# The order of a paired step's weight splits and mixes, with two weight sums of each pair moved to accumulating transfers

**Profile.** How to read it: one execution, slowest core, us unless ns; L and a number is a source line. 1 busy time by engine, 2 the same in 40 slices (tenths; PEclk the granted TensorE clock), 3 DMA queues, 4 the chain that set the end, 5 groups by cost and what they waited for, 6 DMA issues and landing times.

```text
span 1978.9 us, 26352 instructions
## 1 busy us (share of the span) xinstructions
PE 1968.0 (99%) x9272; PEld 1624.1 (82%) x9272; DVE 1425.0 (72%) x1462; ACT 738.8 (37%) x1024; POOL 170.8 (9%) x152
## 2 busy tenths in 40 slices
PE   9999999999999999999999999999999999999999
PEld 7878878888888888888878788788888888888887
DVE  6488988899656765667555888898996666556564
ACT  3333233335533233333434233323355333433333
POOL 5630000000030002122033000000000000000000
PEclk9999999999999999999999999999999999999999
DMA  6543423322342324343244323334223323232321
GB/s 228 172 155 109 132 94 130 128 96 90 107 154 96 117 97 149 106 149 118 96 146 133 133 95 128 102 117 136 97 80 101 125 88 128 96 117 96 117 96 43
DMA packets 68534, 232.36 MB, mean 117 GB/s; under 512 B 9332, under 2 KB 10748, under 8 KB 68456
## 3 DMA queue, kind: packets, MB, share of 16 engines
q1 hardware_dynamic: 60520, 210.16, 32.1%
q0 software_dynamic: 7488, 20.98, 3.3%
q10 hardware_dynamic: 448, 0.24, 0.0%
HBM read 230.27 MB, written 1.08 MB: 117 GB/s over the span
## 4 chain that ended last, share of the span: by engine, by line
PE 97%; DVE 2%; issue 1%; DMA 0%; ACT 0%; POOL 0%; DVEq 0%
PE main L452 27%; PE main L454 27%; PE main L453 27%; PE top L583 5%; PE top L452 3%; PE top L454 3%; PE top L453 3%; PE gps L505 1%; PE gps L517 1%; DVE w_lo L1173 0%; DVE act_lo L1185 0%; DMA eo_sh<-in_tbl,idx 0%; DVE eo_b L1291 0%; PE gps L492 0%; DVE x_mix_a L1484 0%
## 5 line engine op out<-in xcount | busy, mean ns | idle before, releaser
L452 PE MATMUL main<-act_hi,w_hi 128*128 128x512 f32 (+1 forms) x2408 | 937.8, 389 | 4.9 <-DVE w_lo L1173 4.9
L453 PE MATMUL main<-act_lo,w_hi 128*128 128x512 f32 (+1 forms) x2408 | 936.1, 389 | 0.0
L454 PE MATMUL main<-act_hi,w_lo 128*128 128x512 f32 (+1 forms) x2408 | 936.0, 389 | 0.0
L780 ACT ACTIVATE w_hi<-raw 128x1024 fp32r<-128x1024 f32 x336 | 354.4, 1055 | 1117.5 <-PE main L454 1012.4
L1173 DVE TENSOR_TENSOR w_lo<-raw,w_hi 128x1024 fp32r<-128x1024 f32 x336 | 408.8, 1217 | 480.2 <-ACT w_hi L780 478.6
L452 PEld LDWEIGHTS main<-act_hi,w_hi 128*128 128x128 f32 x2408 | 452.0, 188 | 107.8 <-issue 12.9
L454 PEld LDWEIGHTS main<-act_hi,w_lo 128*128 128x128 f32 x2408 | 452.1, 188 | 93.3
L453 PEld LDWEIGHTS main<-act_lo,w_hi 128*128 128x128 f32 x2408 | 452.1, 188 | 93.2
L1298 DVE TENSOR_TENSOR slots<-slots,prod 128x1024 f32<-128x1024 f32 (+2 forms) x202 | 245.1, 1213 | 6.0
L443 POOL DMA_INDIRECT slots<-in_tbl,idx x144 | 165.8, 1151 | 892.8 <-DVE act_lo L1185 604.9
L1185 DVE TENSOR_TENSOR act_lo<-slots,act_hi 128x512 fp32r<-128x512 f32 x216 | 132.9, 688 | 0.5 <-ACT act_hi L1004 0.3
(11 more groups left out here) (129 smaller groups left out, 1004.0 us busy)
## 6 DMA issues: line engine op xcount, KB each, us to landing
raw<-in_w SPq DMA_DIRECT2D x304, 512.0 KB, 3.4
gate_b<-tasks_dram SPq DMA_DIRECT2D x32, 512.0 KB, 5.0
raw<-in_w_top SPq DMA_DIRECT2D x32, 512.0 KB, 3.4
raw<-in_w_first SPq DMA_DIRECT2D x16, 512.0 KB, 3.8
gate_b<-tasks_dram SPq DMA_DIRECT2D x16, 256.0 KB, 5.2
slots<-in_tbl,idx POOLq DMA_INDIRECT x144, 3.2
gate_b<-gates_dram SPq DMA_DIRECT2D x2, 512.0 KB, 3.9
raw<-in_w_top SPq DMA_DIRECT2D x4, 256.0 KB, 2.5
```

The costliest lines, as they stand in the source:

```text
L452: nc.tensor.matmul(dst, lhs_hi, rhs_hi, start=start, stop=False)
L453: nc.tensor.matmul(dst, lhs_hi, rhs_lo, start=False, stop=False)
L454: return nc.tensor.matmul(dst, lhs_lo, rhs_hi, start=False, stop=stop)
L780: nc.scalar.activation(w_hi[0:parts, slot, 0:cols], raw[0:parts, rawslot, 0:cols], ACT.Copy)\
```

**Old kernel.**

| | before |
|---|---|
| time, median of 3 runs (us) | 1980.54 (1980.31 to 1980.63) |
| profiled execution: its time, its span (us) | 1980.96, 1978.9 |
| TensorE matmul busy (PE) | 1968.0 us, 99% |
| VectorE busy (DVE) | 1425.0 us, 72% |
| ScalarE busy (ACT) | 738.8 us, 37% |
| GpSimd busy (POOL) | 170.8 us, 9% |
| granted TensorE clock | 9 in all 40 slices (nine tenths or more) |
| software queue (GpSimd's transfers) | 20.98 MB, 3.3% of 16 engines |

**Task.**

```python
e = jnp.stack([tbl_0[ids[:, 0]], ..., tbl_4[ids[:, 4]]], axis=1)

def _ple_layer(x, W, b, Gw, Gb, Gsw=None, Gsb=None):
    xe = x[:, EXPERT_IN_IDX, :]
    eo = jax.nn.relu(jnp.einsum('bed,edh->beh', xe, W) + b)
    gates = jax.nn.softmax(jnp.einsum('btd,tdk->btk', x[:, :T, :], Gw) + Gb, axis=-1)
    task_out = jnp.einsum('btk,btkh->bth', gates, eo[:, SEL, :])
    if Gsw is None:
        return task_out
    gs = jax.nn.softmax(x[:, T, :] @ Gsw + Gsb, axis=-1)
    shared_out = jnp.einsum('be,beh->bh', gs, eo)
    return jnp.concatenate([task_out, shared_out[:, None, :]], axis=1)

z = _ple_layer(_ple_layer(e, W0, b0, G0w, G0b, Gs0w, Gs0b), W1, b1, G1w, G1b)
h = jnp.concatenate([z.reshape(1024, -1), dense_ctx], axis=1)
h = jnp.maximum(h @ W_top1 + b_top1, 0.0)
h = jnp.maximum(h @ W_top2 + b_top2, 0.0)
y = h @ W_top3
```

**Modification.** Six things change in the paired step. In VectorE's order, the low part of unit 2 is made after the first two leftover gating operations instead of after all of them, and that of unit 3 after two mixes and one rest. The four mixes are made in another order: `MIX1` first, `MIX3` and `MIX4` last. The sums `a21+a22` and `a11+a21` leave VectorE: GpSimd's queue copies `a21` to `w_sum`, waits for that, adds `a22` to it with an accumulating transfer, and adds `a11` to `a21` with another. VectorE's sum `a11+a21+a22` of the next pair is issued once, and waits for both transfers. The waits of ScalarE and TensorE follow the new counts. The evacuations of the pairs now raise the counter of plain evacuations one pair at a time, in place of one instruction at the end.

```diff
 PRODUCTS, RING = 7, 4
 COLS, QUART = N // 2, KT // 2 * P
-CHAIN_ACT, CHAIN_DVE, SUMS = 5, 2, 4
+CHAIN_ACT, CHAIN_DVE, SUMS = 4, 2, 2
 IDX = NBT + (ROWSETS * HALVES - NBT) * Q4
...
         mix_tmp = (prod[:, :, :], eo_b[:, 0:2, :])

-        MIX3, MIX1, MIX2, MIX4 = mixed(x_mix_a, 0), mixed(x_mix_a, 1), mixed(x_mix_b, 0), mixed(x_mix_b, 1)
+        MIX1, MIX2, MIX3, MIX4 = mixed(x_mix_a, 1), mixed(x_mix_a, 0), mixed(x_mix_b, 1), mixed(x_mix_b, 0)
         MOVING = (X11, MIX1, MIX2, X21, MIX3, X22, MIX4)
...
             return w_sum[:, :] if i == 1 else raw_quad(off, n, (0, None, 0, 1, 2, 1, 3)[i])

-        def sums_before(h, g):
+        def sum_ready(h, g):

             n, i = divmod(g, PRODUCTS)
-            return (h * PAIRED + n) * SUMS + {1: 1, 2: 3, 4: 2, 5: 4}.get(i, 0)
+            m = h * PAIRED + n
+            return {1: (sum_q1, 16 * (m + 1)), 2: (quad_sum, SUMS * m + 1), 4: (sum_q3, 16 * (m + 1)),
+                    5: (quad_sum, SUMS * m + 2)}.get(i)

...
                       1: [U_T1N + 2 * (STEP + MT1) + u for u in (0, 3, 6, 9)],
                       2: [later + u for u in (1, 3, 5, 7)], 3: [later + u for u in (9, 10, 12, 13)]})
+            def early_sums(h):
+
+                U = places(h)[1] + U_SH1
+                off = U % RAW
+                for n in range(PAIRED):
+                    m, u = h * PAIRED + n, PLAIN + 2 * n
+                    a11, _, a21, a22 = (raw_quad(off, n, q) for q in range(4))
+                    if m:
+                        pool.wait_ge(quad_lo, (m - 1) * (PRODUCTS - 1) + 2)
+                        pool.wait_ge(quad_sum, SUMS * (m - 1) + 1)
+                    for c in range(2):
+                        pool.wait_ge(raw_in[(off + u + c) % RAW], (U // RAW + (off + u + c) // RAW) * 16 + 16)
+                    pool.dma_start(w_sum[:, :], a21).then_inc(sum_begun, 16)
+                    pool.wait_ge(sum_begun, 16 * (m + 1))
+                    pool.dma_start(w_sum[:, :], a22, accum_op=ALU.add).then_inc(sum_q1, 16)
+                    pool.dma_start(a21, a11, accum_op=ALU.add).then_inc(sum_q3, 16)
+
             for h in range(HALVES):
+                if h:
+                    early_sums(0)
                 for t in X_ORDER[h]:
...
                                 x_rows(t)[:, at:at + D // Q4], None, tables[t].rearrange("v (q n) -> (v q) n", q=Q4),
                                 bass.IndirectOffsetOnAxis(ap=idx[:, c:c + 1], axis=0)).then_inc(x_in[bt], 16)
+            early_sums(1)

...
                 strips(1, U + 1, range(3, KT))

-            def product(h, U, g):
+            def product(h, U, E, g):

                 n, i = divmod(g, PRODUCTS)
                 m = h * PAIRED + n
                 pe.wait_ge(*quad_ready(h, U, g, quad_hi, hi_split))
                 pe.wait_ge(*quad_ready(h, U, g, quad_lo, lo_split))
                 if i == 0 and n >= 2:
-                    pe.wait_ge(chained, CHAIN_ACT * (m - 1))
+                    pe.wait_ge(evac_done, E + PLAIN + 2 * (n - 1))
                 if i == 1:
                     if n:
                         pe.wait_ge(chained, CHAIN_ACT * (m - 1) + 4)
                     else:
-                        pe.wait_ge(mix_lo, 4 * h + 2)
+                        pe.wait_ge(mix_lo, 4 * h + 1)
                 if i == 2:
                     pe.wait_ge(chained, CHAIN_ACT * m + 1)
                     if n == 0:
-                        pe.wait_ge(mix_lo, 4 * h + 3)
+                        pe.wait_ge(mix_lo, 4 * h + 2)
                 if i == 4:
                     pe.wait_ge(chained, CHAIN_ACT * m + 3)
+                    if n == 0:
+                        pe.wait_ge(mix_lo, 4 * h + 3)
                 if i == 6:
...
                 expert(1, U + 3, E + 3, between=open_bank)
                 for g in range(PAIRED * PRODUCTS):
-                    product(h, U, g)
+                    product(h, U, E, g)
                 task_logits(J, mixed_by)
...
                     if i != 3:
                         return
-                    pe.wait_ge(chained, CHAIN_ACT * PAIRED * (h + 1))
-                    pe.wait_ge(joined, CHAIN_DVE * PAIRED * (h + 1))
                     pe.wait_ge(dense_rdy, 2 * (h + 1))
...
                 else:
                     act.wait_ge(*done_product(h, U, g - RING))
-                act.wait_ge(quad_sum, sums_before(h, g))
+                if sum_ready(h, g):
+                    act.wait_ge(*sum_ready(h, g))
                 ins = nc.scalar.activation(ring(w_hi, g), quad_source(off, g), ACT.Copy)
...
                     evacuate(main[u % 2][:, :], eo_sh[:, u, :], bias1[:, u:u + 1])

+                def mix_hi_of(dst, tmp, sums):
+
+                    act.wait_ge(mix_sum, 4 * h + sums)
+                    mix_part(dst, tmp)
+
                 act.wait_ge(unit_done, U + 1)
                 split_hi(0, (off + 2) % RAW, V + (off + 2) // RAW)
                 act.wait_ge(*waits)
                 out_of(0)
-                for i, dst in enumerate((MIX3, MIX1)):
-                    act.wait_ge(mix_sum, 4 * h + i + 1)
-                    mix_part(dst, mix_tmp[i])
+                mix_hi_of(MIX1, mix_tmp[0], 1)
                 act.wait_ge(unit_done, U + 2)
                 split_hi(1, (off + 3) % RAW, V + (off + 3) // RAW)
                 out_of(1)
-                for i, dst in enumerate((MIX2, MIX4)):
-                    act.wait_ge(mix_sum, 4 * h + i + 3)
-                    mix_part(dst, mix_tmp[i])
+                mix_hi_of(MIX2, mix_tmp[1], 2)
                 out_of(2)
                 pair_raw(U, off, 0)
-                for g in range(2):
-                    quad(h, U, off, g)
+                quad(h, U, off, 0)
+                mix_hi_of(MIX3, mix_tmp[1], 4)
+                quad(h, U, off, 1)
+                mix_hi_of(MIX4, mix_tmp[0], 4)
                 out_of(3)
...
                             act.wait_ge(*done_product(h, U, g))
                         if i == 0:
-                            if n:
-                                act.wait_ge(joined, CHAIN_DVE * m)
                             nc.scalar.activation(B, A, ACT.Copy).then_inc(chained, 1)
...
                             nc.scalar.activation(eo_sh[:, u, 0:COLS], A, ACT.Relu, bias=b0).then_inc(chained, 1)
                         if i == 6:
+                            act.wait_ge(joined, CHAIN_DVE * (m + 1))
                             nc.scalar.activation(eo_sh[:, u + 1, 0:COLS], B, ACT.Relu, bias=b1, scale=-1.0)\
-                                .then_inc(chained, 1)
+                                .then_inc(evac_done, 2)
                         if g + RING < PAIRED * PRODUCTS:
                             if i == 3:
                                 pair_raw(U, off, n + 1)
                             quad(h, U, off, g + RING)
-                act.wait_ge(chained, CHAIN_ACT * PAIRED * (h + 1))
-                act.wait_ge(joined, CHAIN_DVE * PAIRED * (h + 1))
-                nc.scalar.activation(warm[:, 1:2], warm[:, 0:1], ACT.Copy).then_inc(evac_done, 2 * PAIRED)
                 split_hi(0, (off + DENSE_HOST) % RAW, V + (off + DENSE_HOST) // RAW)
...
             def quad_sum_of(h, off, n, which):

-                first = (h * PAIRED + n) * SUMS
-                a11, a12, a21, a22 = (raw_quad(off, n, q) for q in range(4))
-                dst, x, y, needs = {"21+22": (w_sum[:, :], a21, a22, 0), "11+21": (a21, a11, a21, 1),
-                                    "11+21+22": (a11, a11, w_sum[:, :], 2), "all": (a12, a12, a11, 3)}[which]
-                if needs:
-                    dve.wait_ge(quad_sum, first + needs)
-                nc.vector.tensor_tensor(dst, x, y, ALU.add).then_inc(quad_sum, 1)
-
-            def quads_read(h, n, i):
-
-                dve.wait_ge(quad_lo, (h * PAIRED + n) * (PRODUCTS - 1) + i + 1)
-
-            def sums_in_front(h, U, off, n, i):
-
-                if i == 1:
-                    if n:
-                        quads_read(h, n - 1, 1)
-                    u = PLAIN + 2 * n
-                    for c in range(2):
-                        dve.wait_ge(raw_in[(off + u + c) % RAW], (U // RAW + (off + u + c) // RAW) * 16 + 16)
-                    quad_sum_of(h, off, n, "21+22")
-                if i == 2:
-                    quad_sum_of(h, off, n, "11+21")
-                if i == 3:
-                    quads_read(h, n, 0)
-                    quad_sum_of(h, off, n, "11+21+22")
-                if i == 4:
-                    quads_read(h, n, 3)
-                    quad_sum_of(h, off, n, "all")
+                m = h * PAIRED + n
+                a11, a12, _, _ = (raw_quad(off, n, q) for q in range(4))
+                if which == 2:
+                    dve.wait_ge(quad_lo, m * (PRODUCTS - 1) + 1)
+                    dve.wait_ge(sum_q1, 16 * (m + 1))
+                    dve.wait_ge(sum_q3, 16 * (m + 1))
+                    nc.vector.tensor_tensor(a11, a11, w_sum[:, :], ALU.add).then_inc(quad_sum, 1)
+                else:
```

(49 more changed lines are left out.)

**Forecast.** TensorE, busy for 99% of the span, was taken to bound the kernel. Winning 2 us in each half, 4 us in all, less some tenths in the first pair, made 3.5 us net and 1977.0 us, range 1975.6 to 1983.0 us.

**Outcome.** Change in run time: +0.76%.

The changed kernel took 1993.98 us (median of 5 runs, 1993.13 to 2001.07) against 1980.57 us before: a ratio of 1.0076, 95% interval 1.0064 to 1.0088.

The account below looks back on a forecast made before the run.

Parts of the forecast that it names:

- only 4.9 us of waits could be won: Paired step, both halves: four TensorE waits for low parts of units 2 and 3, 4.9 us, 0.25% at most.
- the new order wins about 2 us in each half: Paired step: earlier low parts of units 2 and 3 cut TensorE's waits, 4 us in all, 3.5 us net.
- the one at unit 3: TensorE's wait for unit 3's low part, made some 2 us earlier: 0.4 us of waiting was estimated to remain.
- the chain of copy, addition and second addition fits: GpSimd's three transfers in each pair: 7.3 us, to end within the 8.7 us a pair leaves.
- the slack of 1.4 us: Transfers of each pair: time left over beside the chain, called thin but taken to hold.
- Its length, 7.3 us: Transfers of each pair: two landings of 3.2 us and one issue of 0.95 us more, read from the gathers.
- Its budget, 8.7 us: A pair's 10.08 us less about 1.4 us of VectorE work for the third sum and next low part.
- The collision: Weight loads run beside the transfer chain in the pairs; named as making the slack thin, given no size.
- The slower side named in the prediction: Chain of about 10 us: four later pairs per half wait 1.3 us, about 1987 us; chance of over 0.2% slower 0.23.

**Why the prediction was wrong.**

The forecast was 1977.0 us within 1975.6 to 1983.0 us; the changed kernel took 1993.98 us.

**The main cause.** VectorE's sum `a11+a21+a22` for the next pair (the third sum below) waits for two accumulating transfers of 256 KB, and these share the DMA engines with the weight loads of the next pair. In pair 2 of the first half (pairs counted from 0) the chain of copy and two additions took 11.28 us, VectorE waited 5.99 us for the last addition, and TensorE 3.71 us for the low part behind it. In the profiled run, 12.5 us of such waits and 6.6 us of longer matmul time at a lower clock stand against 2.9 us won. With the weight loads of units 8 to 15 cut to an eighth, and the transfers untouched, the kernel took 1978.02 us instead of 1993.98, the chain took 8.0 to 8.8 us in pairs 1 to 4, and in its profile TensorE had no wait inside the pairs. With the same order of work and the two moved sums back on VectorE it took 1980.25 us. So the loss belongs to the transfers, and to their meeting with the loads.

**That TensorE bounds the kernel, and that only 4.9 us of waits could be won,** held: nothing measured was below the 1975.6 us that this leaves.

**That the new order wins about 2 us in each half,** by earlier low parts of units 2 and 3 (the third and fourth weight slab of the step), was too much. In the profile the wait at unit 2 vanished; the one at unit 3 stayed at 0.98 us where 0.4 had been estimated. Unit 3's low part came 1.7 us earlier instead of 2: the low part of unit 2 had to wait 0.43 us for ScalarE's copy, and the second mix, which now needs the first, followed it by 1.26 instead of 1.13 us. That leaves 2.9 us, and with the small weight loads, where the transfers were in time, the kernel was 2.8 us below the kernel before (1978.02 against 1980.82 us). With both sums on VectorE it was 0.6 us below, no more than can be measured: 1.0 us were lost again as waits in the first pair, and 1.3 us as longer matmul time whose cause stays open.

**That the chain of copy, addition and second addition fits,** 7.3 us in the 8.7 us that a pair leaves for it, with the slack of 1.4 us taken to hold, was the step that failed, in three terms of its sum:

- Its length, 7.3 us, came from gathers of half the size, two landings of 3.2 us and one issue of 0.95 us. With 256 KB the two additions took 3.3 and 4.6 us at the least and 4.0 and 5.7 us by median to land. The first was issued 2.6 us behind the copy and the second 0.5 us later, so it was the second addition that had been priced too low. The chain took about 8.0 us without a collision.
- Its budget, 8.7 us, was counted from the moment when `w_sum` is free. In pair 2 of the first half the chain began only when that pair's weights had landed, at 494.88 us. TensorE was ready for the product at 503.84, and sum and low part took 1.40 us (506.16 to 507.56), so there were 503.84 - 1.40 - 494.88 = 7.56 us. By that, an estimate, a chain of 8.0 us would already have cost about 0.5 us here.
- The collision had been named and given no price. The chains of pairs 2 and 4, which run beside weight loads, took 9.6 to 12.9 us. The loads are delayed as well, the two of pair 3 to 6.0 us from 4.0. The two loads that pair 2's chain began behind, issued beside the additions of pair 1, landed after 4.1 us instead of 3.8; so that chain began late mostly by a load's own length, and little by the collision. The page "DMA: Bandwidth & Descriptors" of the Trainium skill (section "Queues, rings and completion order") says that each engine takes turns between the queues that have work for it. The trace agrees as far as it goes: the engines' share is 1.03 in the stretch where both run, and both land later than alone, the loads as said, the additions after up to 6.7 and 8.0 us instead of 3.3 and 4.6.

**The slower side named in the prediction,** a chain of about 10 us, waits of 1.3 us in four pairs of each half and 1987 us (slower by over 0.2% had a chance of 0.23), was the right mechanism with the wrong size: two waits in each half, of 1.7 to 4.9 us, 12.5 us in all. And it left out the clock: in the stretch behind the 3.71 us wait the granted clock was 0.81, and matmul busy time grew by 6.6 us in the whole. With idle matmuls put ahead of the waits the clock stayed at 1.00 in the profiled run, the fastest of four at 1992.59 us, though the median did not fall (1996.54 us).

**What to carry to other kernels.**

Work that is taken from an engine with slack (VectorE was 72% busy) and given to transfers is worth at most the waits of the bounding engine that it ends, here under 5 us, and it puts a transfer's landing into the chain. Count its budget from the latest of what starts it to the moment when the consumer must begin, and read in the same rows what else moves over the DMA engines in that stretch: with 1 MB of weights in each pair, landings with medians of 4.0 and 5.7 us came to as much as 6.7 and 8.0 us. Where the consumer works in a fixed order, as VectorE does in this kernel, a late landing also holds up what stands behind it: here the low part that TensorE waited 3.71 us for.

**What the runs showed of the hardware.**

- An accumulating transfer of 256 KB within SBUF landed 3.3 us after its issue at the least, a plain copy of the same size in 2.3 us; of 32 KB, the first addition landed in 2.1 us and the second, issued 0.5 us behind it, in 2.4 us at the least. The Trainium skill, in "DMA: Bandwidth & Descriptors" (section "Anatomy of one DMA — SWDGE (gpsimd) path"), gives a fixed 2.0 us and bytes over 436 GB/s, by which 256 KB would be an estimated 2.6 us. The copy agrees within 0.3 us; the measured addition is 0.7 us longer, and beside weight loads it took up to 6.7 us.
- Waits of 1.12 and 1.33 us in the kernel before and of 1.72 us after were followed by a granted clock of 1.00. Behind a wait of 2.21 us it was 0.71 in the 5 us from 1495, behind the 3.71 us wait 0.81 in the 5 us from 505, and behind the 4.9 us wait 0.74 in the 10 us from 1520. In the timeline behind the 3.71 us wait, matmuls of 256 columns then started about 0.21 us apart instead of 0.12, for some 3 us, before the clock came back.
- Spread is a sign of its own. The kernels with additions beside full weight loads scatter by 6 to 15 us from run to run (1978.54 to 1993.78 with one addition left), the one with small loads by 1.3 us, and the one with both sums on VectorE by 0.5 us.
